# A graph network in three gather passes: a fourth raw unit, early gathers at both seams, another order at the edge pass's end

### Which function is being tuned?

```python
def _gat(x, src, dst, W, att_src, att_dst, bias, n):
    xw = (x @ W).reshape(n, H, D)
    a_src = jnp.einsum('nhc,hc->nh', xw, att_src)
    a_dst = jnp.einsum('nhc,hc->nh', xw, att_dst)
    logits = jax.nn.leaky_relu(a_src[src] + a_dst[dst], NEG_SLOPE)
    ex = jnp.exp(logits - segment_max(logits, dst)[dst])
    alpha = ex / (segment_sum(ex, dst)[dst] + EPS)
    return segment_sum(xw[src] * alpha[..., None], dst).mean(axis=1) + bias
...
h = relu(_gat(x, 1) + x @ lW1 + lb1)
x = layernorm(x + _gat(h, 2) + h @ lW2 + lb2)
ef = concatenate([x[src], x[dst]], axis=-1)
att = relu(ef @ W_lin.T + b_lin)
ex = exp(att - segment_max(att, dst)[dst])
new = segment_sum(ex / segment_sum(ex, dst)[dst] * ef, dst) @ W_out.T + b_out
out = layernorm(x + new)
```

### What was edited?

- RAW becomes 4. `raw_coefs` of units 2 and 3 move on PE and ACT from ahead of the loop into its iterations 0 and 1; there PE makes the sums of the current unit first, then the raw coefficients of the unit two on, then the fronts of the next. ACT stages the indices of units 6 and 7 (the seventh and eighth) ahead of its part of `raw_coefs`. The product `outside` (a range test on the edges) goes behind the first `mosts`.
- At both seams POOL's unit 0 waits for the rows of units 0 to 127 only, and unit 1 for all rows. Unit 0 is gathered with early indices, in which each node that belongs to the last LATE = 3 units' rows is replaced by a zero row (NOWHERE). These rows are added afterwards: ACT makes one-hots of unit 0's edges against the late rows (`late_one_hots`, in iterations 121, 123 and 125 of passes 0 and 1), PE multiplies them with the late rows (`late_rows`, 36 products, behind the last row), DVE adds the result to unit 0's gathered rows (`add_late`, two operations at the first seam, three at the second). PE and ACT wait for these adds (`fixed`). The last unit's row gets a buffer of its own. `runs_of_edges` goes ahead of `add_late` and `split_own`.
- More zero rows are filled in tables 2 and 3 (464 instead of 128); SP loads unit 0's sources broadcast to 112 partitions (`src_wide`).
- In the edge pass, from unit ENDING = 120 on, `turn_stops` and `turn_begins` go behind `shares3`, and `last_row` between `near` and its transpose.

The core of the diff:

```diff
-    RAW = 3
+    RAW = 4
+    LATE = 3
+    NOWHERE = 2 * NT - 1
+    ZEROED = (P + LATE * W) // 4
...
-            for t in range(3):
-                sp.dma_start(tab[t][N:NT, :], zeros[0:NT - N, 0:tab[t].shape[1]]).then_inc(table1_out, 16)
+            sp.dma_start(tab[0][N:NT, :], zeros[0:NT - N, 0:2 * HALF]).then_inc(fills_out, 16)
+            for t in (1, 2):
+                w = tab[t].shape[1]
+                sp.dma_start(tab[t][NT - 4 * ZEROED:NT, :].rearrange("(p r) c -> p r c", r=4),
+                             zeros[0:ZEROED, 0:w].unsqueeze(1).to_broadcast([ZEROED, 4, w])).then_inc(fills_out, 16)
...
+                        sp.dma_start(src_wide, src[0:UE].partition_broadcast(W)).then_inc(end_in, 16)
...
             for p in range(3):
-                if p > 0:
-                    pool.wait_ge(row_stored, 32 * NU * p)
                 for c in units(pool):
                     n = NU * p + c.u
+                    if p > 0 and c.below(2):
+                        pool.wait_ge(row_stored, 32 * (NU * p if c.at_least(1) else NU * p - LATE))
+                        pool.sem_inc(go, 1)
...
+            def early_indices(p, table, done):
+                nc.vector.tensor_copy(idx_f[:, p - 1, :], table[:, 0, :]).then_inc(prep_step, 1)
...
+                nc.vector.tensor_scalar(idx_far[:, p - 1, :], idx_f[:, p - 1, :], fix_two[:, 0:1], float(NOWHERE),
+                                        ALU.is_ge, ALU.mult).then_inc(prep_step, 1)
...
+                nc.vector.tensor_tensor(idx_early[:, p - 1, :], idx_f[:, p - 1, :], idx_far[:, p - 1, :], ALU.max).then_inc(idx_made, 1)
...
+            def add_late(p):
+                rows_0 = rows_of[p]
+                dve.wait_ge(first_in[0], first_landed(p, unit(0)))
+                dve.wait_ge(rows_in[0], rest_landed(p, unit(0)))
+                dve.wait_ge(fix_made, p)
+                for bank, j0, j1 in zip(fix_banks[p - 1], fix_chunks[p - 1], fix_chunks[p - 1][1:]):
+                    nc.vector.tensor_tensor(rows_0[:, j0:j1, :], rows_0[:, j0:j1, :],
+                                            bank.rearrange("p (j c) -> p j c", j=j1 - j0), ALU.add).then_inc(fixed, 1)
...
             for p in range(2):
+                if p == 1:
+                    runs_of_edges()
+                    dve.wait_ge(runs_made, 2 * RUNS * RUNS + 3)
+                    early_indices(2, idx_run, 76)
+                    add_late(p)
                 for u in range(2):
                     for step in range(4):
                         split_own(p, unit(u), step)
-                if p == 1:
-                    runs_of_edges()
...
+                if c.at_least(ENDING + 1) and not c.at_least(NU - 1):
+                    last_row(c.u - 3, c.plus(-3))
...
             for c in units(dve, NU - 2):
-                turn_stops(c.plus(1))
-                turn_begins(c.plus(2))
-                if not c.below(2):
-                    last_row(c.u - 2, c.plus(-2))
+                ending = c.at_least(ENDING)
+                if not ending:
+                    turn_stops(c.plus(1))
+                    turn_begins(c.plus(2))
+                    if not c.below(2):
+                        last_row(c.u - 2, c.plus(-2))
...
                 shares3(c)
+                if ending:
+                    turn_stops(c.plus(1))
+                    turn_begins(c.plus(2))
...
+            def stage_early(p):
+                act.wait_ge(idx_made, 4 + p)
+                nc.scalar.activation(idx_now[:, 0, :], idx_early[:, p - 1, :], ACT.Copy).then_inc(idx_staged, 1)
+            def late_one_hots(p, w):
...
+                nc.scalar.activation(fix_away if p == 0 else fix_away.rearrange("k (j i a) -> k j i a", i=RUNS, a=QUAD),
+                                     edges, ACT.Abs, bias=fix_bias[0:W, w:w + 1]).then_inc(fix_ready, 1)
+                act.wait_ge(fix_ready, done + 1)
+                nc.scalar.activation(fix_hot[:, w, :], fix_away, ACT.Relu, bias=ones[0:W, 0:1], scale=-1.0).then_inc(fix_ready, 1)
...
+                if p == 1:
+                    act.wait_ge(fixed, 2)
                 strip_of(p, unit(0))
...
+                    if p == 0 and c.below(RAW - 2):
+                        stage_indices(p, c.plus(RING))
+                        raw_coefs(c.u + 2)
+                        act.wait_ge(x_kept, NXG + c.u + 3)
                     strip_of(p, c.plus(1))
...
+                    for w in range(LATE):
+                        if c.at_least(NU - 10 + 2 * w) and c.below(NU - 9 + 2 * w):
+                            late_one_hots(p, w)
                 a, b, c, d = [unit(u) for u in range(TAIL, NU)]
+                stage_early(p + 1)
...
+            def late_rows(p):
+                n = NU * (p + 1)
+                pe.wait_ge(fix_ready, 2 * LATE * (p + 1))
+                pe.wait_ge(sums_kept, n)
+                pe.wait_ge(row_kept_v, n)
+                pe.wait_ge(row_kept_a, n)
+                for w in range(LATE):
...
+                        for j in range(j0, j1):
+                            done = nc.tensor.matmul(at[:, j - j0, :], fix_hot[:, w, P * j:P * j + P], late, start=w == 0 and j == j0, stop=w == LATE - 1,
+                                                    skip_group_check=True)
+                done.then_inc(fix_made, 1)
...
                     own_part(p, c.plus(1))
+                    if p == 0 and c.below(RAW - 2):
+                        sums_of(n, c)
+                        raw_coefs(c.u + 2)
+                        pe.wait_ge(x_kept, NXG + c.u + 3)
```

More of the change, by code:

```diff
@@ L301, in build @@
         mix = [sb_late(f"mix{k}", [W, D]) for k in range(2)]
+        with nc.sbuf_tensor("fix_hot", [W, LATE, UE], F32) as fix_hot:
+            pass
         SMAX = H + H * (D + 1)
@@ L547, in build @@
         TAIL = NU - 4
+        ENDING = NU - 11
         def units(eng, end=NU):
```

165 lines of the change are left out of this document (110 added, 55 removed).

### Where does the old version spend its time?

The page is one execution under the profiler, slowest core; times in us unless marked ns, Lnnn a source line. Parts: engine busy times, 40 slices in busy tenths (PEclk is TensorE's granted clock), DMA queues, the critical chain, the costliest instruction groups (busy, mean ns, idle before and its releaser), DMA issues.

```text
span 5965.1 us, 86680 instructions
## 1 busy us (share of the span) xinstructions
PE 3913.1 (66%) x21983; PEld 3593.3 (60%) x21983; DVE 3695.3 (62%) x9515; ACT 2954.0 (50%) x5691; POOL 4439.0 (74%) x4701
## 2 busy tenths in 40 slices
PE   5655555555555566666666666657777777777776
PEld 5655555555555455555555555547777777777776
DVE  5544444444444555555555555558888888888888
ACT  3333333333333355555555555546666666666665
POOL 7777777777777677777777777767777777777775
PEclk7666656565666565655565655556565555555565
DMA  7322222222222222222222222223333333333332
GB/s 160 76 63 63 63 63 63 63 63 63 63 63 63 55 67 66 66 66 66 66 66 65 67 64 66 66 65 90 90 89 89 89 90 89 90 89 90 89 90 65
DMA packets 329060, 444.76 MB, mean 75 GB/s; under 512 B 138906, under 2 KB 230454, under 8 KB 328400
## 3 DMA queue, kind: packets, MB, share of 16 engines
q0 software_dynamic: 150112, 217.85, 18.1%
q10 hardware_dynamic: 25824, 132.87, 7.0%
q1 hardware_dynamic: 153040, 93.06, 6.1%
HBM read 407.90 MB, written 39.55 MB: 75 GB/s over the span
## 4 chain that ended last, share of the span: by engine, by line
POOL 71%; issue 24%; DVE 1%; DMA 1%; PE 1%; POOLq 1%; ACT 0%; SPq 0%; ACTq 0%; DVEq 0%
POOL rows L1086 71%; DMA tab<-row 0%; PE psum L2129 0%; PE psum L2066 0%; DMA rel_t<-rel_row 0%; DMA w_pair<-in_L_gnn_lW 0%; DVE share L1403 0%; DVE psum L1338 0%; POOLq L1073 0%; PE psum L2034 0%; PE psum L2054 0%; DMA w_heads<-in_L_gnn_W 0%; DMA rows<-tab,idx_now 0%; DVE most L1343 0%; POOLq L1081 0%
## 5 line engine op out<-in xcount | busy, mean ns | idle before, releaser
L1086 POOL DMA_INDIRECT rows<-tab,idx_now x4653 | 4394.2, 944 | 1475.3 <-issue 1416.7
L2129 PE MATMUL psum<-share,rows 128*65 128x132 f32 (+10 forms) x6240 | 1181.0, 381 | 0.0
L1338 DVE TENSOR_TENSOR_SCAN psum<-cut,psum 48x224 f32<-48x224 bf16 (+3 forms) x524 | 450.3, 882 | 1079.4 <-PE psum L2100 1063.0
L2129 PEld LDWEIGHTS psum<-share,rows 128*65 128x65 f32 x6240 | 1095.5, 224 | 5.7
L2100 PE MATMUL psum<-ident,strip 128*48 128x128 f32 (+1 forms) x786 | 208.2, 402 | 1049.9 <-ACT strip L1743 1049.6
L2224 PE MATMUL psum<-own,hot_t 112*128 112x64 f32 x3126 | 646.5, 399 | 322.3 <-DVE mix L1575 303.9
L2224 PEld LDWEIGHTS psum<-own,hot_t 112*128 112x128 f32 x3126 | 624.7, 308 | 347.6 <-issue 243.1
L2100 PEld LDWEIGHTS psum<-ident,strip 128*48 128x48 f32 (+1 forms) x786 | 82.8, 133 | 1134.9 <-issue 1121.5
L2240 PE MATMUL psum<-hot,prob 128*128 128x112 f32 x3120 | 665.2, 407 | 11.0 <-DVE prob L1569 11.0
L2240 PEld LDWEIGHTS psum<-hot,prob 128*128 128x128 f32 x3120 | 646.2, 318 | 11.1 <-DVE prob L1569 11.1
L1719 ACT ACTIVATE away<-rel_t,minus_row 112x1536 f32<-112x1536 bf16 (+1 forms) x393 | 611.7, 1557 | 22.2 <-DMA rel_t<-rel_row 16.0
(11 more groups left out here) (253 smaller groups left out, 5532.9 us busy)
## 6 DMA issues: line engine op xcount, KB each, us to landing
rel_t<-rel_row ACTq DMA_DIRECT2D x128, 672.0 KB
rows<-tab,idx_now POOLq DMA_INDIRECT x4653, 2.5
rel_t<-rel_runs ACTq DMA_DIRECT2D x64, 672.0 KB
own<-tab SPq DMA_DIRECT2D x262, 63.0 KB
cut<-cut_row SPq DMA_DIRECT2D x130, 120.2 KB
tab<-row SPq DMA_DIRECT2D x131, 112.0 KB
tab<-row SPq DMA_DIRECT2D x131, 63.0 KB
own<-tab SPq DMA_DIRECT2D x131, 56.0 KB
```

Source lines behind the costliest of these rows:

```text
L1086: nc.gpsimd.indirect_dma_start(rows_of[p][:, G * c.s + j, 0:D] if raw else rows_of[p][:, G * c.s + j, :], None, x if raw else halves[p], b ...
L1338: done = nc.vector.tensor_tensor_scan(running, cuts[:, 0:-1], values, NEG, ALU.add, ALU.max)
L2129: done = nc.tensor.matmul(summed[:, :, LO[j]:HI[j]], rows_g[:, at + j, 0:D + 1], of[:, j, :, 0:SUBS[j]], start=not opened, stop=j == chunk ...
```

### How fast was the old version?

| | us |
|---|---|
| median of 3 runs | 5965.42 (5965.09 to 5968.81) |
| the profiled execution | 5966.92 |
| its span, first to last instruction | 5965.1 |
| POOL busy in it | 4439.0 |
| DVE, PE, ACT busy | 3695.3, 3913.1, 2954.0 |

### Did it help?

The edit saved 0.54% of the run time.

The changed kernel takes 5934.9 us (median of 5 runs, 5932.28 to 5937.22) beside 5966.85 for the kernel before (5 runs, 5965.09 to 5968.81): a ratio of 0.9946 [0.9931, 0.996], faster by 32 us. Forecast: 5932.8, between 5923 and 5941. The profiled execution took 5932.28, with a span of 5930.1; that of before 5966.92. So 34.64 us went between the two traces, where the sum had 32.65.

What follows compares the result with a forecast made beforehand. It took the kernel as bound by POOL's string of row gathers at one pitch. Gains of 13.75 + 15.0 + 1 + 2.9 = 32.65 us gave 5934.3 for the profiled execution, 5932.8 us as median, range 5923 to 5941.

Steps and rivals of the forecast that it cites:

- Start: Start of the kernel: a fourth raw unit fills POOL's 12.13 us wait; of 11.8 us about 1 us stays.
- the price of the raw coefficients inside the loop: PE in iterations 0 and 1: each raw-coefficient step takes 8.2 us, with PE's clock granted 0.50.
- the walk: PE's steps at the start, timed in turn: sums of unit 0 done at 100.7, of unit 2 near 144.
- near 136: Start, PE's clock high: each raw step shrinks by 4 us and the sums of unit 2 come near 136.
- the start's gain stays whole: Rival at the start: PE's clock goes up early, POOL isn't held, 10 us more, 5922.8 us; chance 0.13.
- Seam 1: Between passes 0 and 1: unit 0 starts after unit 127's store, unit 1 follows without a gap; gain 13.75 us.
- Seam 2: Second seam between passes: unit 0 is done before the last row allows unit 1; gain 15.0 us, one whole unit.
- I leave the path to the last store as it is: Seam 2: the last row still allows unit 1 at 3975.24, as in the kernel before.
- What the seams pay: Both seams: PE's 36 late products take 8.1 us each seam (upper bound 16.1); POOL doesn't see the added work.
- End: Behind the last gather: the path to `near`'s transpose shortens from 5.42 to about 2.5 us; gain 2.9 us, bounds 0 and 2.9.
- if DVE gets that far ahead in ten units: Condition for the end's 2.9 us: DVE builds its lead in ten units, waiting 1.1 us or more in each now.
- The fills: Start: larger zero fills of tables 2 and 3 cost 2.2 us of transfers as bound, 0 on the path.

Runs made afterwards that it cites:

- raw_double: Changed kernel with PE making unit 3's raw products four times instead of once (36 products more): 5946.17 us, 0.9966 of the kernel before.
- again: The changed kernel run once more, nothing altered: 5937.78 us, 0.9952 of the kernel before.
- end_all: Changed kernel with the ending's order of the edge pass in all units from the sixth on: 5934.0 us, 0.9945 of the kernel before.
- raw3: Changed kernel with only the fourth raw unit undone (RAW = 3): 5950.4 us, 0.9956 of the kernel before.
- heads_early: Changed kernel with the two loads of `w_heads` issued at about 41 us: 5927.16 us, 0.9933 of the kernel before.
- best: Changed kernel with the `w_heads` loads early and the ending's order in all units: 5926.47 us, 0.9931 of the kernel before.

### Why was the prediction right, point by point?

**Start: forecast 1 us, measured 8.1 in the profiled execution, 3.6 and 7.3 in the two other traces.** The mechanism was right. The 12 us behind `x_tab` went, POOL ran into PE, and it is PE's sums of unit 2 that let unit 7's 12th gather go, after a hold of 4.84 us where about 10 were forecast. The step that failed is the price of the raw coefficients inside the loop, 8.2 us each "at 0.50", and with it the range's middle. PE's timeline of the changed kernel:

```profile
71.09 0.31 PE L2156 MATMUL psum<-ident,w_lin_in 64*64 64x64 f32 x1 [9.99 <-DMA w_heads<-in_L_gnn_W]
...
86.42 3.57 PE L2178 MATMUL psum<-w_pair,x_tab 64*128 64x4 f32 x16
...
96.10 4.84 PE L2238 MATMUL psum<-share,rows 128*65 128x52 f32 x24 [0.41 <-DVE share L1440]
...
104.01 2.48 PE L2178 MATMUL psum<-w_pair,x_tab 64*128 64x4 f32 x16
...
119.19 1.95 PE L2178 MATMUL psum<-w_pair,x_tab 64*128 64x4 f32 x16
...
132.55 4.21 PE L2238 MATMUL psum<-share,rows 128*65 128x52 f32 x24
```

Up to there the walk holds to 0.3 us (sums of unit 0 near 96, done at 100.7). Then the same products take 3.57 us ahead of the loop, 2.48 in unit 2's step and 1.95 in unit 3's. The windows say why (PEclk is the third number from the end):

```profile
90.00:101.00 11.00, 7.68 (x59) 7.00 (x60) 5.20 (x15) 0.91 (x5) 8.26 (x10) 0.50 0.19 31
101.00:107.00 6.00, 5.33 (x36) 4.60 (x34) 0.00 (x0) 2.13 (x6) 4.48 (x6) 0.78 0.17 29
107.00:113.00 6.00, 2.85 (x25) 2.43 (x26) 3.99 (x13) 4.04 (x7) 4.54 (x5) 0.50 0.39 75
113.00:122.00 9.00, 7.93 (x60) 7.37 (x59) 1.37 (x4) 2.45 (x8) 6.80 (x8) 0.86 1.27 100
```

0.50 is the lower level, 1.2 GHz of 2.4. In the second stretch PE had worked almost without a gap since 96.10 (sums, then the raw step), and the clock was up for part of it; in the third it waited for ACT's strips and DVE's segment maxima, and the clock was down; in the fourth, with sums and a raw step in one piece, it was up for most. What raises it isn't shown: from 73 to 98 us in the kernel before PE was as busy, 24.15 of 25 us, at 0.50. So the raw steps took 5.8 and 4.8 us, and the sums of unit 2 ended at 136.8 and not at 144. The text had this as its other bound ("near 136") and as half of a rival, but took the low level for both steps, because 0.50 was granted while the raw units ran in one piece. That row was the wrong neighbour: in every trace with such a step (raw_double's heavier one aside) it took 4.8 to 5.9 us. How much of the gain is left differs from run to run, since the clock and the landing of `w_heads` do. In "again" both steps took 5.9 us and POOL was held 7.0; in end_all `w_heads` landed at 77.3 instead of 71.0, the steps took 5.9 and 5.6 us, and nothing of the gain was left. The rival "the start's gain stays whole" came true only when those loads went early: 145.67 to 133.31 is 12.4 us.

**Seam 1: 13.75 forecast, 12.1 measured. Seam 2: 15.0 and 13.1.** The early unit is worth a whole unit at each, as worked out (14.8 and 14.7 by taking it away). The mis-sized terms are the stores' times. At seam 1 it is unit 127's store, which the working let go out as before, 4.86 us after the last gather: it went out at 5.92 and took 1.70 instead of 1.62, so unit 0 waited 7.58 us, where 6.4 were forecast. (The 1.62 was the last store's; unit 127's own store had taken 3.15 before, beside the load of code, and that this load now falls elsewhere is luck.) The last store's 3.5 us cost only 0.3 there, ahead of unit 1, and a gather of 1.11 us the rest. Where the later 5.92 comes from shows in the 2 us behind the last gather, in which PE makes a unit's fronts. Before and after (PEclk is the third number from the end):

```profile
1976.98:1978.98 2.00, 1.54 (x14) 1.36 (x14) 1.09 (x3) 0.63 (x2) 0.94 (x1) 1.00 0.20 32
1968.88:1970.88 2.00, 1.58 (x9) 1.51 (x10) 0.70 (x2) 0.63 (x2) 0.94 (x1) 0.51 0.18 31
```

PE was granted the upper level there before, and the lower one now. All fourteen traces part this way: 0.94 to 1.00 and unit 127's store at 4.8 to 4.9 us in five (both of the kernel before, raw3, heads_early, best), 0.50 to 0.65 and the store at 5.5 to 5.9 in nine. The nine are those in which POOL was held at the start; how the start reaches so far isn't shown.

At seam 2, "I leave the path to the last store as it is" failed: unit 1 goes 0.9 us behind the landing of the last store, which took 2.73 us instead of 1.82, beside the load of code. It also went out 25.0 us after the last gather instead of 24.1, but that place moves by itself: 24.7 in before's second trace, 23.9 to 25.2 with the change. So unit 1 waited 4.52 us, where up to 4 were forecast, and unit 0 8.52, where 7.2 were. Where no code load fell on the last store (raw3, raw_double), the seam took 27.3 and 27.1 us, 14.4 and 14.7 less than before's 41.75, nearly the 15.0.

What the seams pay was mis-sized as well, and cost nothing, as forecast. PE's late products, seam 1 and seam 2:

```profile
1988.33 10.49 PE L2284 MATMUL psum<-row,fix_hot 112*128 112x72 f32 x48 [0.62 <-ACT row_end L1899]
1998.61 5.33 PE L2284 MATMUL psum<-row_end,fix_hot 112*128 112x72 f32 x24
...
3952.66 8.56 PE L2284 MATMUL psum<-row,fix_hot 112*128 112x128 f32 x48 [0.94 <-DVE row_end L1502]
3961.06 2.84 PE L2284 MATMUL psum<-row_end,fix_hot 112*128 112x128 f32 x24
```

36 products stand as 72 records: the trace counts an f32 product twice. The price of 0.224 us was that of a record (x24 in the earlier trace rows are 12 products), so 36 products come to 16.1 us by that row, twice the 8.1 of the text; measured 15.8 and 11.4. At seam 1 DVE's run copies ran from 1987.89 to 2007.64 and covered them; at seam 2 the sums were done at 3963.9, and `near` of unit 0 came at 3967.88, 26.4 us earlier than in the earlier trace rows, while unit 0's first gather came 37.4 earlier. POOL waited for none of it. The gathers beside the copies stayed at 0.94 but for the two of 1.1 us.

**End: 2.9 forecast, 1.5 measured** (27.9, 28.4, 27.5 in three traces, against 29.4 and 30.1 before and 29.7 with the old order: 1.8 on average). The path of 2.5 us was right; the condition, "if DVE gets that far ahead in ten units", wasn't met. The lead per unit was read off DVE's old wait (1.1 us) and left out that `near` would then wait for PE. With the order in all units the forecast 2.9 came out, 6.81 to 3.89, at the point where it was worked out.

**The fills.** Forecast 2.2 us of transfers, none on the path. SP's issue of the two new fills (L937) took 17.6 us, from 8.5 to 26.2, and moved all that SP loads behind them, `w_in` from 12.1 to 26.2. Nothing on POOL's path moved: it starts unit 4 as soon as unit 3 is out. That `w_heads` came later for it in some traces isn't excluded. Another difference is seen: with four raw units POOL gathers while `w_heads` is loaded (251 to 348 packets of its queue within the load), with three it hardly does (0 to 36). Neither was tried alone.

### What carries over to other kernels?

When work is moved into a gap of the bottleneck engine, find the next thing that holds that engine and then what starts that thing: here the gap was filled at once, PE took back from a third to all of the 12.4 us, and two small loads queued last in the preparation, moved to an idle stretch of their queue, gave the rest. An order that needs an engine to be ahead must be begun early enough to build the lead, and the lead must be checked against every engine it waits for. When a price is taken from a row, check what the row counts: an f32 product here is two records, and the clock of the stretch is part of the price.
